# LayerNorm statistics from accumulated sums and ScalarE squares instead of VectorE batch-norm statistics

## The diff under test

The two `bn_stats` and the `bn_aggr` go. The mean now comes from a row sum that the residual instruction accumulates (`accum_out`), and the mean of the squares from two `Square` activations on ScalarE, whose full-size output goes to `xstg` and is not read. A new function `stC1a2b`, called behind `stC1b_a`, forms the variance as mean of squares minus squared mean, and holds Ln and Exp, which before stood in `stC1a2`.

```diff
                     scalar=stp[:, 2:3], in1=xres[par][:, 512 * eh:512 * eh + 512],
-                    op0=OP.mult, op1=OP.add)
+                    op0=OP.mult, op1=OP.add,
+                    accum_out=stp[:, 3 + eh:4 + eh])
...
-            def bno(e, eh=eh, par=par, stp=stp):
-                return e.bn_stats(out=stp[:, 3 + 6 * eh:9 + 6 * eh],
-                                  in_=hb[par][:, 512 * eh:512 * eh + 512])
-            S.emit("vector", bno, reads=[f"hb{par}_{eh}"], writes=[stok[3 + eh]])
+            def sqo(e, eh=eh, par=par, stp=stp):
+                return e.activation(out=xstg[eh][:, 0:512],
+                                    in_=hb[par][:, 512 * eh:512 * eh + 512],
+                                    func=AF.Square,
+                                    accum_out=stp[:, 5 + eh:6 + eh])
+            S.emit("scalar", sqo, reads=[f"hb{par}_{eh}"],
+                   writes=[stok[5 + eh], f"xstg{eh}"])
...
-            S.emit("vector", lambda e, stp=stp: e.bn_aggr(
-                out=stp[:, 15:17], in_=stp[:, 3:15]),
-                reads=[stok[3], stok[4]], writes=[stok[15]])
-            S.emit("vector", lambda e, stp=stp: e.tensor_scalar_add(
-                out=stp[:, 18:19], in0=stp[:, 16:17], scalar1=1e-5),
-                reads=[stok[15]], writes=[stok[18]])
+            S.emit("vector", lambda e, stp=stp: e.tensor_tensor(
+                out=stp[:, 7:8], in0=stp[:, 3:4], in1=stp[:, 4:5], op=OP.add),
+                reads=[stok[3], stok[4]], writes=[stok[7]])
             S.emit("vector", lambda e, stp=stp: e.tensor_scalar_mul(
-                out=stp[:, 17:18], in0=stp[:, 15:16], scalar1=-1.0),
-                reads=[stok[15]], writes=[stok[17]])
+                out=stp[:, 17:18], in0=stp[:, 7:8], scalar1=-1.0 / D),
+                reads=[stok[7]], writes=[stok[17]])
+
+        def stC1a2b(t):
...
+            S.emit("vector", lambda e, stp=stp: e.tensor_tensor(
+                out=stp[:, 8:9], in0=stp[:, 5:6], in1=stp[:, 6:7], op=OP.add),
+                reads=[stok[5], stok[6]], writes=[stok[8]])
+            S.emit("vector", lambda e, stp=stp: e.tensor_scalar(
+                out=stp[:, 16:17], in0=stp[:, 8:9], scalar1=1.0 / D,
+                scalar2=1e-5, op0=OP.mult, op1=OP.add),
+                reads=[stok[8]], writes=[stok[16]])
+            S.emit("vector", lambda e, stp=stp: e.tensor_tensor(
+                out=stp[:, 25:26], in0=stp[:, 17:18], in1=stp[:, 17:18], op=OP.mult),
+                reads=[stok[17]], writes=[stok[25]])
+            S.emit("vector", lambda e, stp=stp: e.scalar_tensor_tensor(
+                out=stp[:, 18:19], in0=stp[:, 25:26], scalar=-1.0,
+                in1=stp[:, 16:17], op0=OP.mult, op1=OP.add),
+                reads=[stok[25], stok[16]], writes=[stok[18]])
             S.emit("scalar", lambda e, stp=stp: e.activation(out=stp[:, 19:20], in_=stp[:, 18:19], func=AF.Ln),
...
             stC1b_a(t)
+            stC1a2b(t)
             stC1b_b(t)
```

More of the change, by code:

```diff
@@ L522, in hop @@
                     scalar=stp[:, 2:3], in1=xres[par][:, 512 * eh:512 * eh + 512],
-                    op0=OP.mult, op1=OP.add)
+                    op0=OP.mult, op1=OP.add,
+                    accum_out=stp[:, 3 + eh:4 + eh])
             S.emit("vector", hop, reads=[f"ps_a{eh}", stok[2], f"xres{par}"],
-                   writes=[f"hb{par}_{eh}"])
-            def bno(e, eh=eh, par=par, stp=stp):
-                return e.bn_stats(out=stp[:, 3 + 6 * eh:9 + 6 * eh],
-                                  in_=hb[par][:, 512 * eh:512 * eh + 512])
-            S.emit("vector", bno, reads=[f"hb{par}_{eh}"], writes=[stok[3 + eh]])
+                   writes=[f"hb{par}_{eh}", stok[3 + eh]])
+            def sqo(e, eh=eh, par=par, stp=stp):
[5 more added lines that the diff above has]
+                   writes=[stok[5 + eh], f"xstg{eh}"])
         def stC1a2(t):
@@ L534, in stC1a2 @@
             stok = [f"st2{par}_{k}" for k in range(28)]
-            S.emit("vector", lambda e, stp=stp: e.bn_aggr(
-                out=stp[:, 15:17], in_=stp[:, 3:15]),
-                reads=[stok[3], stok[4]], writes=[stok[15]])
-            S.emit("vector", lambda e, stp=stp: e.tensor_scalar_add(
-                out=stp[:, 18:19], in0=stp[:, 16:17], scalar1=1e-5),
-                reads=[stok[15]], writes=[stok[18]])
-            S.emit("vector", lambda e, stp=stp: e.tensor_scalar_mul(
-                out=stp[:, 17:18], in0=stp[:, 15:16], scalar1=-1.0),
-                reads=[stok[15]], writes=[stok[17]])
+            S.emit("vector", lambda e, stp=stp: e.tensor_tensor(
+                out=stp[:, 7:8], in0=stp[:, 3:4], in1=stp[:, 4:5], op=OP.add),
+                reads=[stok[3], stok[4]], writes=[stok[7]])
+            S.emit("vector", lambda e, stp=stp: e.tensor_scalar_mul(
+                out=stp[:, 17:18], in0=stp[:, 7:8], scalar1=-1.0 / D),
+                reads=[stok[7]], writes=[stok[17]])
+        def stC1a2b(t):
+            par = t % 2
+            stp = st2[par]
+            stok = [f"st2{par}_{k}" for k in range(28)]
+            S.emit("vector", lambda e, stp=stp: e.tensor_tensor(
[12 more added lines that the diff above has]
+                reads=[stok[25], stok[16]], writes=[stok[18]])
             S.emit("scalar", lambda e, stp=stp: e.activation(out=stp[:, 19:20], in_=stp[:, 18:19], func=AF.Ln),
```

## The computation

```python
x = x + attn(layernorm(x), Q, K, VO)      # x: 4 x 4096 x 1024, float32, rank 64
x = x + ffn(layernorm(x), weight)

def _layernorm(x, eps=1e-5):
    m = mean(x);  v = var(x)
    return (x - m) / sqrt(v + eps)

def attn(x, Q, K, VO):
    scores = (x @ Q.T) @ (x @ K.T).T / sqrt(1024)
    return softmax(scores) @ (x @ VO)

def ffn(x, weight):
    w_scale = mean(abs(weight)) + 1e-8
    w_quant = clip(round(weight / w_scale), -1, 1)
    a_scale = max(abs(x), axis=-1) + 1e-8
    a_quant = clip(round(x / a_scale * 127), -128, 127)
    return (a_quant @ w_quant.T) * (w_scale * a_scale / 127)
```

## The kernel as it stood

| what | before |
|---|---|
| time, median of 2 runs | 705.56 us (705.21 to 705.9) |
| the profiled execution's own time | 705.71 us |
| its span on the slowest core (core 6) | 704.2 us |
| spans of the 8 cores | 692.3 to 704.2 us |
| TensorE matmul busy | 555.7 us (79%) |
| VectorE busy | 511.4 us (73%) |
| ScalarE busy | 258.9 us (37%) |
| VectorE in the window 380 to 520 us | 125.6 of 140 us busy |
| TensorE in the window 380 to 520 us | 120.1 of 140 us busy |
| VectorE's share of the chain that ended last | 50% |

### Profiler output for the unedited kernel

One profiled execution on the slowest core, in us unless ns is written; L12 is line 12 of the kernel. 1 busy time (PEld: TensorE's weight loads), 2 busy tenths in 40 slices (PEclk: granted clock), 3 DMA queues, 4 the chain that ended last, 5 costly groups with the idle time before them and its releaser, 6 DMA issues.

```text
span 704.2 us, 9643 instructions; the slowest of 8 cores (692.3 to 704.2 us)
## 1 busy us (share of the span) xinstructions
PE 555.7 (79%) x3225; PEld 271.0 (38%) x3284; DVE 511.4 (73%) x829; ACT 258.9 (37%) x519; POOL 9.4 (1%) x22
## 2 busy tenths in 40 slices
PE   1099998878858879979888889789798898897803
PEld 0055554444434434434434434334343344343301
DVE  3244544665753168888888889888888888888883
ACT  1245675243333442441532523514415415235100
POOL 0000000000000000000000000000000000000000
PEclk9999999999999889999999999999899999999966
DMA  4733665334250000010100100100101001000000
GB/s 130 228 103 108 182 183 185 110 111 160 89 180 1 1 30 31 31 60 1 61 30 31 61 30 31 61 31 31 60 1 61 30 31 61 30 31 31 0 30 31
DMA packets 12881, 47.29 MB, mean 67 GB/s; under 512 B 1440, under 2 KB 1440, under 8 KB 12832
## 3 DMA queue, kind: packets, MB, share of 16 engines
q1 hardware_dynamic: 10528, 38.28, 17.3%
q0 software_dynamic: 2304, 8.39, 2.9%
HBM read 38.27 MB, written 8.39 MB: 66 GB/s over the span
## 4 chain that ended last, share of the span: by engine, by line
DVE 50%; PE 27%; issue 12%; DMA 7%; ACT 2%; DVEq 1%; SPq 1%; POOL 0%; ACTq 0%; POOLq 0%
DVE sbuf_s L600 20%; PE ps_a L312 13%; DVE cbuf L596 11%; PE ps_kq L631 4%; DMA wstg<-ww 3%; DVE sbuf_s L591 3%; DVE hb L520 2%; DMA hb<-vo 2%; PE ps_a L483 2%; PE ps_t L296 2%; PE ps_kq L328 2%; DVE outb L648 2%; DVE cbuf L587 1%; DVE st L558 1%; DVE st L527 1%
## 5 line engine op out<-in xcount | busy, mean ns | idle before, releaser
L483 PE MATMUL ps_a<-V,PT 128*128 128x512 bf16 x992 | 236.4, 391 | 3.0 <-issue 1.8
L483 PEld LDWEIGHTS ps_a<-V,PT 128*128 128x128 bf16 x1024 | 100.6, 100 | 117.4 <-issue 11.7
L600 DVE TENSOR_TENSOR sbuf_s<-sbuf_s,cbuf 128x1024 f32<-128x1024 f32 x112 | 137.2, 1225 | 11.6
L312 PE MATMUL ps_a<-VOc,xnT 128*128 128x512 bf16 x493 | 121.2, 400 | 3.2 <-ACT xkT L335 1.8
L620 ACT COPY aqT<-ps_t 128x512 bf16<-128x512 bf16 x32 | 17.2, 589 | 198.4 <-PE ps_t L614 198.4
L596 DVE TENSOR_SCALAR cbuf<-sbuf_s 128x1024 f32<-128x1024 f32 x112 | 77.7, 694 | 12.3 <-DVE sbuf_s L600 0.5
L474 ACT COPY PT<-ps_t 128x1024 bf16<-128x1024 bf16 x64 | 64.9, 1015 | 55.5 <-PE ps_t L469 55.5
L631 PE MATMUL ps_kq<-wqT,aqT 128*128 128x512 bf16 x248 | 74.0, 459 | 10.0 <-ACT aqT L620 9.4
L312 PEld LDWEIGHTS ps_a<-VOc,xnT 128*128 128x128 bf16 x512 | 51.0, 103 | 62.7 <-issue 14.9
L289 DVE TENSOR_SCALAR aq<-xstg,st 128x1024 bf16<-128x1024 f32 x32 | 26.0, 811 | 46.2 <-ACT st L280 25.1
L296 PE MATMUL ps_t<-ident,aq 128*128 128x128 bf16 x256 | 21.3, 231 | 42.1 <-DVE aq L289 42.1
(11 more groups left out here) (85 smaller groups left out, 455.7 us busy)
## 6 DMA issues: line engine op xcount, KB each, us to landing
xstg<-xb SPq DMA_DIRECT2D x32, 512.0 KB, 4.2
wstg<-ww SPq DMA_DIRECT2D x16, 512.0 KB, 5.5
xres<-xb SPq DMA_DIRECT2D x16, 512.0 KB, 3.3
y<-outb POOLq DMA_DIRECT2D x16, 512.0 KB, 2.9
wstg<-vo SPq DMA_DIRECT2D x4, 512.0 KB, 6.2
hb<-vo SPq DMA_DIRECT2D x4, 512.0 KB, 7.7
xres<-qw SPq DMA_DIRECT2D x1, 256.0 KB, 3.7
xres<-kw SPq DMA_DIRECT2D x1, 256.0 KB, 5.0
```

The lines of the kernel that those rows point to most:

```text
L312: last = e.matmul(ps_a[eh], xnT[par][:, 128 * j:128 * j + 128], VOc[:, 1024 * j + 512 * eh:1024 * j + 512 * eh + 512], start=(j == 0), sto ...
L483: last = e.matmul(ps_a[eh], PT[:, 128 * kb:128 * kb + 128], V[:, 1024 * kb + 512 * eh:1024 * kb + 512 * eh + 512], start=(kb == 0), stop=( ...
L600: S.emit("vector", lambda e: e.tensor_tensor(out=sbuf_s[:], in0=sbuf_s[:], in1=cbuf[:], op=OP.subtract), reads=["s_a", "s_b", "cbuf"], wri ...
```

## Forecast, written ahead of the run

VectorE was taken to pace the second half's sixteen tiles (27.93 us each), TensorE close behind. VectorE's terms summed to about 0; TensorE's wait, about 0.15 us on 16 tiles, added 2.4 us to 705.56: 708 us, range 699 to 719.

## On the chip

The kernel now needs 2.5% more time.

| what | before | after |
|---|---|---|
| time, median | 705.8 us (10 runs) | 724.66 us (11 runs) |
| ratio to before | | 1.0249, 95% interval 1.0226 to 1.0273 |
| span of the profiled execution, core 6 | 704.2 us | 719.0 us |
| VectorE busy | 511.4 us | 497.0 us |
| ScalarE busy | 258.9 us | 279.4 us |

The kernel is slower by 2.5%, although VectorE, the engine that paced it, is busy 14 us less. The ratio leaves out runs in which the chip was disturbed; the medians do not. The two spans are of core 6 in both profiled executions; the mean periods are taken from the starts of the last rounding instruction (the one that writes `aq`) of each tile, and 13 times their difference of 1.14 us is 14.8 us, the whole difference of the spans. So nothing outside the second phase has to be explained.

The account below looks back on a forecast made before the run.

Parts of the forecast that it names:

- That TensorE would start the feed-forward later: ScalarE's queue, second-half tiles: squares ahead of the copies feeding the feed-forward matmuls make these start some 2.5 us later.
- That most of the delay would be absorbed: TensorE, second-half tiles: about 4 us idle per tile absorbs most, leaving 0 to 0.4 us, about 0.15, on 16 tiles.
- That the duration of the feed-forward would stay as it was: Feed-forward matmuls on TensorE: the prediction counted only their later start, with no term for longer duration or lower clock.
- VectorE's own sum: VectorE, each second-half tile: -1.7 + 0.9 + 0.55 + 0.2 us, about 0 per tile.
- The centring: VectorE, each second-half tile: without two statistics instructions and the aggregate, centring and maximum start about 1.7 us earlier.
- come back: VectorE, behind the maximum: dependent one-element instructions add about 0.9 us, uncovered Ln and Exp on ScalarE about 0.55 us.
- the two accumulator reads: VectorE's residual instruction: two sums riding on it cost some 0.1 us each if they need a read.
- The strongest other side named: Second-half tiles: later feed-forward not absorbed, TensorE paces at about 29 us a tile, 722 us; slower by over 2%: 0.11.

## Looking back

### Why the prediction was wrong

Forecast were 708 us and no change beyond 2%, with a range up to 719; measured were 724.66 us, slower by 2.5%. The main cause: the two squares stand ahead of the two `aqT` copies in ScalarE's queue, so the feed-forward matmuls start about 2 us later, TensorE idles 2.55 us in front of them and then runs a part of them, in some tiles most, at half its clock (granted clock 0.55 to 0.73 over the feed-forwards looked at), and VectorE's output instruction, which reads their result, waits 0.59 to 2.13 us for them in every tile, 1.40 us on average. With the squares put behind those copies and nothing else changed the kernel took 702.08 us instead of 724.66, faster than before the change; with the squares alone added to the kernel before it took 735.18 us.

- **That TensorE would start the feed-forward later**, by 2.5 us, because the squares come first, was right in its mechanism; it was 1.95 us. The copies behind the squares were put at about 4.5 us after the last rounding instruction begins (the one that writes `aq`); in one tile looked at they began at 3.81.
- **That most of the delay would be absorbed, leaving 0 to 0.4 us a tile**, was the step that failed. It measured 1.40 us of waiting, and 1.14 us more a tile in all. The argument was that TensorE idled about 4 us of a tile. Idle time elsewhere in the tile doesn't help this chain; what counts is the time between the end of the feed-forward and the output instruction that reads it, and the forecast had no term for it. The one feed-forward that it looked at lasted 3.61 us, at full clock. In ten of the 13 tiles of the kernel before it lasted 4.78 to 5.30 us (granted clock 0.68 in the one looked at), so in a tile like that it ended 7.88 us after the last rounding instruction began and the output instruction came at 9.26: 1.4 us of room, for a delay of 1.95 us. With the change VectorE also reaches the output instruction 0.3 us sooner, which takes from the room.
- **That the duration of the feed-forward would stay as it was** went unsaid into the sum: the change of the clock was put at nothing, without a reason. With TensorE idle 2.55 us in front of it, it grew from 4.80 to 5.72 us on average, up to 6.45. In the changed kernel with that wait filled by ten matmuls whose result nobody reads, it took 3.40 to 3.62 us, and the kernel 700.26 us, although the feed-forward started as late. So the 1.40 us are the late start and the low clock together; the late start at full clock would have ended at 4.53 + 3.61 = 8.14 us, before VectorE is ready at about 8.9.
- **VectorE's own sum**, forecast as about 0 a tile, was a gain of 0.3 to 0.4 us: without the wait, the output instruction comes at 8.98 us instead of 9.30. The centring starts 3.78 us after the last rounding instruction begins, instead of 5.43 (both in tiles without another wait), 1.65 us earlier, as forecast with 1.7. From the start of the maximum to the first instruction that needs Exp it is 2.59 us instead of 1.33, so 1.26 us come back where 1.45 were forecast; and the two accumulator reads take 82 ns each, not about 0.1 us on top: the first overlaps the second residual instruction, which starts 0.68 us after the first one. This gain is what the two variants without the wait show: 0.7% below the kernel before with the squares behind the copies, 0.9% below it with the wait filled.
- **The strongest other side named**, a later feed-forward that isn't absorbed, TensorE as the pacer at about 29 us a tile and 722 us, was near what happened; slower by over 2% had a chance of 0.11. The mean period is 28.84 us. But TensorE doesn't pace the whole tile: VectorE waits for it once, at one instruction. And nothing there speaks of the clock, without which the late start cost nothing, so that the two numbers came so near is in part luck.

The Trainium skill, page "TensorE: Matmul & The Clock Gate", section "HAM oscillation — how this bites in real kernels", describes a kernel that waits in each of its tiles and so starts each tile's matmuls at the half clock. This trace agrees in kind: the granted clock was 0.55 over the feed-forward of one tile, after a wait of 2.54 us in which it fell. That wait is shorter than the 3 to 5 us that the page gives for the waits of its kernel. The same skill's page "VectorE: DVE Perf Modes", section "Two Vector instructions with no wait between them", says that an operation that also writes its accumulator is two instructions; the trace agrees, with a read of 82 ns behind each residual instruction.

### What to carry to other kernels

Before work is moved to an engine that is mostly idle, look at what already stands in its queue at that point: an in-order engine that is 37% busy can still hold a short copy that others wait for, and the moved work belongs behind that copy. Size the room at the consumer, from the producer's end to the instruction that reads it, over several tiles, and take the duration with TensorE's granted clock beside it. A wait put in front of a burst of matmuls can cost more than its own length: here the feed-forward started 1.95 us later and, at the lower clock, also took 0.92 us longer.

### What the runs showed that was not expected

Useless matmuls in TensorE's wait made the changed kernel 24 us faster (700.26 against 724.66 us): ten of them took 2.32 us of what had been idle time in one tile, and the 16 behind them went from 4.89 to 6.45 us down to 3.40 to 3.62.

The same wait of 0.60 us before the feed-forward goes with different durations. In the kernel before, ten of 13 feed-forwards took 4.78 to 5.30 us (with waits of 0.40 to 0.88 us) and three took 3.61; with the squares behind the copies only four of 13 took 5.30 and nine 3.61 or 3.62. TensorE also idles ahead of the transposes of the rounded tile, which come just before. In the kernel before this earlier idle time sorts the tiles: 0.61 to 0.86 us in the three at 3.61 us, 0.93 to 2.39 us in the other ten. With the squares behind the copies it doesn't: 1.14 to 1.50 us in the nine fast ones, 1.23 to 2.31 us in the four slow ones. So neither idle time alone decides; what does, no run here tells.

Some tiles take about 0.35 us longer than their neighbours. With the squares behind the copies five of 13 take 27.56 to 27.58 us and most others about 27.21. In each of the five the trace shows one stretched gap of 0.46 to 0.48 us between two VectorE instructions of which the second needs the first; elsewhere such gaps are about 0.1 us. That is the whole difference. Why one gap of a tile stretches is left open.
